# Two token routings numbered batch by batch, with scatters, clearing and loads rearranged

**Trace summary.** One profiled execution on the slowest core, in us unless ns is written; L12 is line 12 of the kernel. 1 busy time (PEld: TensorE's weight loads), 2 busy tenths in 40 slices (PEclk: granted clock), 3 DMA queues, 4 the chain that ended last, 5 costly groups with the idle time before them and its releaser, 6 DMA issues. The chain is left out here.

```text
span 1706.5 us, 36583 instructions
## 1 busy us (share of the span) xinstructions
PE 1444.2 (85%) x11476; PEld 1213.1 (71%) x11476; DVE 1129.4 (66%) x2983; ACT 790.1 (46%) x1631; POOL 791.5 (46%) x909
## 2 busy tenths in 40 slices
PE   2438999999999986999991649881999999996999
PEld 2424555555555556999991547770999999996999
DVE  6356667666766644677675954450888888874777
ACT  3403655666565654656561425550444444431222
POOL 5133666666666642555552017774344444442110
PEclk9999999999999997999996559995999999997999
DMA  6968767766777716888873722223766776632231
GB/s 173 233 175 209 183 180 185 183 177 176 189 179 180 183 47 203 250 251 250 249 216 124 226 81 85 84 80 101 234 211 217 216 222 212 214 130 94 84 87 57
DMA packets 195111, 291.49 MB, mean 171 GB/s; under 512 B 22832, under 2 KB 150320, under 8 KB 195024
## 3 DMA queue, kind: packets, MB, share of 16 engines
q1 hardware_dynamic: 169152, 223.36, 46.9%
q0 software_dynamic: 25872, 67.05, 12.8%
HBM read 193.43 MB, written 79.07 MB: 160 GB/s over the span
## 5 line engine op out<-in xcount | busy, mean ns | idle before, releaser
L773 POOL DMA_INDIRECT rows_out<-experts_y,experts_target x282 | 289.5, 1027 | 331.7 <-DVE experts_y L725 180.4
L1181 DVE TENSOR_REDUCE att_maxima<-att_bank_s 128x2 f32<-128x512 f32 (+1 forms) x384 | 257.5, 687 | 136.5 <-PE att_bank_s L927 136.5
L802 POOL DMA_INDIRECT rows_in<-xn,routing_slot x256 | 246.5, 963 | 114.8 <-issue 64.3
L594 PE MATMUL experts_y_ps<-experts_pack,experts_hT 128*128 128x128 f32 x2256 | 274.6, 275 | 0.0
L594 PEld LDWEIGHTS experts_y_ps<-experts_pack,experts_hT 128*128 128x128 f32 x2256 | 264.3, 192 | 0.0
L583 PE MATMUL experts_hid_ps<-experts_x_high,experts_w_high 128*128 128x256 f32 x844 | 251.5, 298 | 0.0
L583 PE MATMUL experts_hid_ps<-experts_x_low,experts_w_high 128*128 128x256 f32 x844 | 239.4, 284 | 0.0
L583 PE MATMUL experts_hid_ps<-experts_x_high,experts_w_low 128*128 128x256 f32 x844 | 239.4, 284 | 0.0
L1124 ACT ACTIVATE att_probs_a<-att_bank_t 128x512 f32<-128x512 f32 x256 | 152.5, 598 | 166.5 <-PE att_bank_t L956 166.5
L956 PE MATMUL att_bank_t<-member,att_k_dense 98*128 98x512 f32 x384 | 185.1, 484 | 2.6 <-DMA member<-att_max_rows 1.5
L923 PE MATMUL att_bank_s<-member,att_q_dense 96*128 96x512 f32 x384 | 172.0, 451 | 9.1 <-DMA member<-stacks 8.2
(11 more groups left out here) (173 smaller groups left out, 2871.9 us busy)
## 6 DMA issues: line engine op xcount, KB each, us to landing
experts_pack<-in_packs SPq DMA_DIRECT2D x70, 768.0 KB
experts_pack<-in_packs SPq DMA_DIRECT2D x71, 578.0 KB
member<-stacks SPq DMA_DIRECT2D x256, 96.0 KB
experts_tok<-rows_in SPq DMA_DIRECT2D x141, 132.0 KB
stacks<-att_parts SPq DMA_DIRECT2D x64, 256.0 KB
att_q_dense<-stacks SPq DMA_DIRECT2D x32, 384.0 KB
att_k_dense<-stacks SPq DMA_DIRECT2D x32, 384.0 KB
rows_in<-zero POOLq DMA_DIRECT2D x9, 1056.0 KB, 14.9
```

The source lines that it names most:

```text
L594: last = nc.tensor.matmul(y_ps[j % 2][:, s, :], hT[j % 2][:, c, s * P:(s + 1) * P], wp(j)[:, o + c * D:o + (c + 1) * D], start=(c == 0), s ...
L773: nc.gpsimd.indirect_dma_start(rows_out, at, y[j % NY][:, s, :], None).then_inc(y_out[j % NY], 16)
L802: nc.gpsimd.indirect_dma_start(rows, at, xn[:, t, :], None).then_inc(scattered, 16)
L1181: nc.vector.reduce_max(maxima[s % 2][:, t, members[0]:members[-1] + 1, g], bank_s[u % 3][:].rearrange("p (m k) -> p m k", m=len(members)), ...
```

**Timings so far.**

| what | value |
|---|---|
| time, median of 3 runs | 1710.15 us (1708.83 to 1710.93) |
| profiled execution | 1708.15 us, span 1706.5 us |
| mean granted TensorE clock | 0.943 |
| TensorE matmul busy | 1444.2 us (85%) |
| VectorE busy | 1129.4 us (66%) |
| ScalarE busy | 790.1 us (46%) |
| GpSimd busy | 791.5 us (46%) |
| indirect scatters to `rows_in` (line 802) | 256, 246.5 us busy |
| clearing transfers (line 1522) | 9 of 1056 KB |

**Computes.**

```
xn = layernorm(x)
# layer 0: causal attention with 16 heads of 8 columns, with biases
# and 8 experts, top 2 by logit, softmax over the two logits
x = x + causal_attention(xn) + sum_k w_k * (gelu(xn @ W1[e_k].T + b1) @ W2[e_k].T + b2)
xn = layernorm(x)
# layer 1: attention with one head of 128 columns, no mask
# and 7 routed experts, top 2, and one shared expert, all gated (silu)
x = x + attention(xn) + swiglu_shared(xn) + sum_k w_k * swiglu[e_k](xn)
```

**Patch.** Each expert gets a region of 8192 + 256 rows of `rows_in`, so a slot no longer depends on how many tokens the experts ahead of it have. Slots are given out for 16 tiles at a time, inside the loop over the groups (`choose`, `count`, `number`). A running count per expert is kept in `taken`. The table of tiles then holds a first row as well as an expert (`row_of_tile`). In place of the clearing transfers, two scatters of zeros per expert and two for the spare tile write the rows behind each expert's last token. Normalised rows are written to `xn` directly, without a copy by DMA. The group loads move from GpSimd's queue to SyncE's, in one program order with the stores of the turned rows. Of layer 1's scatters 48 are issued in the routing stage. Of the four `member` buffers of layer 0 VectorE now clears two at the start of the routing stage and two at the start of attention. The sizes are `many` = 16 tiles, `size` = 8 tiles and `groups` = 8.

```diff
-ROWS = FT * (NT0 + 1)
+REGION = TOKENS + FT
...
+        nc.vector.tensor_tensor(self.spare_of_lane[:], const[:, C_TB:C_TB + n].unsqueeze(2).to_broadcast([P, n, FT // P]),
+                                const[:, C_LANE:C_LANE + FT // P].unsqueeze(1).to_broadcast([P, n, FT // P]), ALU.add)
+        nc.vector.tensor_scalar(jump, self.padded[:], -1.0, float(REGION), ALU.mult, ALU.add)
...
-        nc.vector.tensor_copy(self.expert_of_tile[:], expert_f)
+        nc.vector.tensor_copy(self.expert_of_tile[:], expert_f[0:1, :])
+        chained(nc.vector.tensor_tensor(passed[:, :, 0:E - 1], passed[:, :, 0:E - 1],
+                                        jump[:, 0:E - 1].unsqueeze(1).to_broadcast([P, n, E - 1]), ALU.mult))
+        chained(nc.vector.reduce_sum(row, passed[:, :, 0:E - 1], AX.X))
+        chained(nc.vector.tensor_tensor(row, row, const[:, C_TB:C_TB + n], ALU.add))
+        chained(nc.vector.tensor_scalar(to_spare, row, -1.0, float(E * REGION), ALU.mult, ALU.add))
+        chained(nc.vector.tensor_tensor(to_spare, to_spare, passed[:, :, E - 1], ALU.mult))
+        chained(nc.vector.tensor_tensor(row, row, to_spare, ALU.add))
+        nc.vector.tensor_copy(self.row_of_tile[:], row[0:1, :])
+        chained(nc.vector.scalar_tensor_tensor(self.slot_of_lane[:], row.unsqueeze(2).to_broadcast([P, n, FT // P]), float(tag),
+                                               const[:, C_LANE:C_LANE + FT // P].unsqueeze(1).to_broadcast([P, n, FT // P]),
+                                               ALU.add, ALU.add))
...
+            def choose(b, i):
+                tiles = slice(many * b, many * (b + 1))
+                wide = lambda a: a.unsqueeze(2).to_broadcast([P, many, E])
+                rev = const[:, C_REV:C_REV + E].unsqueeze(1).to_broadcast([P, many, E])
+                dve.wait_ge(logit_read, 2 * b + 2)
+                for top, hot in ((top1, kept1[i]), (top2, kept2[i])):
+                    these = logits[:, tiles, :] if hot is kept1[i] else base[:]
+                    chained(nc.vector.reduce_max(top[:, tiles], these, AX.X))
+                    chained(nc.vector.tensor_tensor(score[:], these, wide(top[:, tiles]), ALU.is_ge))
+                    chained(nc.vector.tensor_tensor(score[:], score[:], rev, ALU.mult))
+                    chained(nc.vector.reduce_max(first[:], score[:], AX.X))
+                    chained(nc.vector.tensor_tensor(hot[:], score[:], wide(first[:]), ALU.is_equal))
+                    if hot is kept1[i]:
+                        chained(nc.vector.scalar_tensor_tensor(base[:], hot[:], -3.0e38, logits[:, tiles, :], ALU.mult, ALU.add))
+                nc.vector.tensor_tensor(hits[i][:], kept1[i][:], kept2[i][:], ALU.add).then_inc(hits_ready, 1)
+            def number(b, i):
+                tiles = slice(many * b, many * (b + 1))
+                dve.wait_ge(counts_ready, b + 1)
+                chained(nc.vector.tensor_tensor(base[:], rank_ps[i][:, 0:many, :],
+                                                taken[:, 0:E].unsqueeze(1).to_broadcast([P, many, E]), ALU.add))
+                chained(nc.vector.tensor_tensor(taken[:, 0:E], taken[:, 0:E], rank_ps[i][:, many, :], ALU.add))
+                for k, hot in enumerate((kept1[i], kept2[i])):
+                    chained(nc.vector.tensor_tensor(score[:], base[:], hot[:], ALU.mult))
+                    chained(nc.vector.reduce_sum(first[:], score[:], AX.X))
+                    nc.vector.tensor_copy(routing.slot[k][:, tiles], first[:])
+                    nc.vector.tensor_scalar(xn[:, tiles, F_SLOT + k], first[:], float(tag), None, ALU.add)
+                    last = nc.vector.tensor_scalar(xn[:, tiles, F_SHIFT + k], const[:, C_TOK + many * b:C_TOK + many * (b + 1)],
+                                                   float(k), None, ALU.add)
+                    if k == 0:
+                        chained(last)
+                last.then_inc(slots_ready, 1)
+                dve.wait_ge(slots_ready, b + 1)
+            for member, semaphore in zero_first:
+                nc.vector.memset(member[:].bitcast(F32), 0.0).then_inc(semaphore, 1)
+            for t in range(groups + 4):
+                if live(t): take_group(t, t % 2)
+                if live(t - 1): inverse_root(t - 1, (t - 1) % 2)
+                if live(t): moments(t, t % 2)
+                if t == 3:
+                    if const_loaded is not None:
+                        dve.wait_ge(*const_loaded)
+                    chained(nc.vector.tensor_copy(taken[:], const[:, C_RUN:C_RUN + E + 1]))
+                if live(t - 5) and t % 2: number((t - 5) // 2, (t - 5) // 2 % 2)
+                if live(t - 3): keep_logits(t - 3, (t - 3) % 2)
+                if live(t - 3) and t % 2 == 0: choose((t - 4) // 2, (t - 4) // 2 % 2)
...
+            nc.vector.tensor_tensor_scan(ends[:], const[:, C_ONE:C_ONE + E], padded[:], 0.0, ALU.mult, ALU.add)
+            chained(nc.vector.tensor_tensor(routing.pad_slot[:], taken[:].unsqueeze(2).to_broadcast([P, E + 1, FT // P]),
+                                            const[:, C_LANE:C_LANE + FT // P].unsqueeze(1).to_broadcast([P, E + 1, FT // P]), ALU.add))
...
-                    sp.wait_ge(xn_ready, g)
-                    sp.dma_start(xn[:, bass.ds(size * (g - 1), size), 0:D], xn_now[1 - i][:]).then_inc(xn_kept[1 - i], 16)
...
+            def load_group(g, i):
+                if results is None:
+                    dst, src = x[:, size * g:size * (g + 1), :], x_in[size * P * g:size * P * (g + 1), :]
+                    src = src.rearrange("(t p) d -> p t d", p=P)
+                else:
+                    wait(sp, added, g - 1)
+                    dst, src = got[i][:], results[0][TOP * size * P * g:TOP * size * P * (g + 1), :]
+                    src = src.rearrange("(t p k) d -> p t k d", p=P, k=TOP)
+                sp.dma_start(dst, src).then_inc(group_in[g], 16)
+            def keep_turned(g, i):
+                sp.wait_ge(xnT_ready, g + 1)
+                sp.dma_start(xnT[:, size * P * g:size * P * (g + 1)], xnT_now[i][:]).then_inc(xnT_kept[i], 16)
+            for g in range(2):
+                load_group(g, g)
+            for t in range(2, groups + 2):
+                if live(t): load_group(t, t % 2)
+                keep_turned(t - 2, t % 2)
...
-            for i in range(2):
-                load_group(0, i)
-            with pool.Fori(1, groups // 2) as turn:
-                for i in range(2):
-                    load_group(turn, i)
-            background(pool, xnT_ready, groups)
+            background(pool, slots_ready)
...
-                wait(act, xn_kept[i], 16 * turn)
                 for t in range(size):
-                    last = nc.scalar.activation(xn_now[i][:, t:t + 1, :], x[:, bass.ds(size * g + t, 1), :], ACT.Identity,
+                    last = nc.scalar.activation(xn[:, size * g + t, 0:D], x[:, size * g + t, :], ACT.Identity,
...
+            for t in range(groups + 2):
+                if live(t - 1): normalise(t - 1, (t - 1) % 2)
+                if live(t):
+                    act.wait_ge(moments_ready, 6 * t + 6)
+                    wait(act, stats_ready, 6 * (t - 1))
+                    nc.scalar.activation(root[t % 2][:], var[t % 2][:], ACT.Sqrt).then_inc(root_ready, 1)
+                if live(t - 2): take_turned(t - 2, t % 2)
...
+            def count(b, i):
+                pe.wait_ge(hits_ready, b + 1)
+                wait(pe, slots_ready, b - 1)
+                for t in range(many):
+                    n = many + 1 - t
+                    nc.tensor.matmul(rank_ps[i][:, t:, :], const_bf[:, C_ONE:C_ONE + P], hits[i][:, t, :].unsqueeze(1).to_broadcast([P, n, E]),
+                                     start=(t == 0), stop=False, skip_group_check=True)
+                nc.tensor.matmul(rank_ps[i][:, 0:many, :], const_bf[:, C_TRI:C_TRI + P], hits[i][:], start=False, stop=True,
+                                 skip_group_check=True).then_inc(counts_ready, 1)
...
+                r = sp.value_load(routing.row_of_tile[0:1, bass.ds(i, 1)], min_val=0, max_val=rows_in.shape[0] - FT)
+                sp.dma_start(tok[j][:], rows_in[bass.ds(r, FT), :].rearrange("(s p) d -> p s d", p=P)).then_inc(tile_in[j], 16)
...
+                nc.vector.tensor_tensor(away[:], tok[j][:, :, F_SHIFT:F_SHIFT + TOP], spare.unsqueeze(2).to_broadcast([P, S, TOP]),
+                                        ALU.subtract).then_inc(target_step, 1)
                 nc.vector.tensor_tensor(match[:], tok[j][:, :, F_SLOT:F_SLOT + TOP], mine.unsqueeze(2).to_broadcast([P, S, TOP]),
                                         ALU.is_equal).then_inc(target_step, 1)
...
-        if first == 0 and rows_zeroed is not None:
-            pool.wait_ge(*rows_zeroed)
         for n in range(first, end):
             t, k = divmod(n, TOP)
-            at = bass.IndirectOffsetOnAxis(ap=routing.slot[k][:, t:t + 1], axis=0)
-            nc.gpsimd.indirect_dma_start(rows, at, xn[:, t, :], None).then_inc(scattered, 16)
```

(128 more changed lines are left out.)

111 lines of the change are left out of this document (38 added, 73 removed).

**Estimate beforehand.** The prediction took layer 1's attention as bound by GpSimd at its end, then by compute after the change, and experts by TensorE. Its terms, 15 + 4 + 4 = +23 us, gave 1733 us, range 1698 to 1758.

**After the run.** The edit cost 1.2% of the run time.

The changed kernel takes 1731.30 us (median of 3 runs, 1728.07 to 1734.02) against 1710.15 us: a ratio of 1.0124, with a 95% interval of 1.0094 to 1.0153. Its profiled execution took 1731.3 us, with a span of 1729.6 us against 1706.5 us.

The account below looks back on a forecast made before the run.

Parts of the forecast that it names:

- the largest term: Layer 1's routing: group loads exposed behind stores in SyncE's order, about 17.5 us per group instead of 8.5; loses 39 us.
- Attention of layer 1: 24 us back: Layer 1's attention: 96 scatters left take 121 us, less than about 137 us of compute, which sets the end; gains 24 us.
- Routing of layer 1: 39 us lost: Layer 1's routing: five exposed loads delay numbering batch 0 some 27 us; 48 scatters end it near 1057 us against 1018.
- Layer 0, up to the first scores: +4 us predicted: Layer 0's routing: order roughly cancels the gains; two VectorE memsets ahead of attention's first step add about 4 us.
- Layer 0, end of attention: +4 us predicted: End of layer 0's attention: the last scatters of padding follow the last addition, about +4 us.
- The way out that the prediction named: Both routings: order costs only 3 us per load, layer 0 gains 15 us; ends near 1690 us; chance of faster 0.25.

**Why the prediction was right, and where its terms were off.**

**The cause.** The kernel became slower (1710.15 to 1731.30 us) because, in both routings, SyncE issues the load of a group only behind the store of the turned rows of three groups earlier, and those rows exist only once the statistics of the group just ahead are done. VectorE then waits for five loads in each routing, 23.9 us in all in layer 0 and 32.3 us in layer 1. In layer 1 about 16.3 us pass from one group's additions to the next, against about 8.5 us before. With the loads issued ahead of the stores, and nothing else changed, the kernel took 1691.39 us beside 1704.20 us for the kernel before: a ratio of 0.9926, where the change has 1.0124. VectorE's waits for those five loads were gone in both routings, and what is left of the change is a gain. The order costs 20.5 us in the routing of layer 0 (first projection at 105.8 us against 85.3 us) and 21.0 us in layer 1 (146.5 against 125.5 us from the first load to that of attention). The reverse holds as well: the kernel before with its loads put in that queue took 1792.04 us beside 1704.20 us. That is more than the change gave; there the store of the normalised rows stands in that queue too.

**The total, 23 us predicted and 21 measured (23.1 us of span), is nearer than its terms.** The misses cancel: +3.5 us in layer 1's routing, +1.2 us in its attention, -6.3 us up to layer 0's first scores, +4.1 us where layer 0's attention ends, and -2.4 us in the other stretches. The mechanism of the largest term held; that the sum came out to 2 us was luck.

The Trainium skill says in "DMA: Bandwidth & Descriptors", section "Issuing engines are not separate DMA queues", that transfers started by any engine run on the same 16 DMA engines and interleave. The traces agree that the move to SyncE did little to a transfer itself (6.2 us to landing before, 5.9 us after). What changed is which instructions stand in front of its issue.

**Attention of layer 1: 24 us back.** The prediction took GpSimd's last scatter as the end of attention in the kernel before, and expected the 96 scatters left there (48 having been issued in the routing stage, 16 of padding added) to fit inside about 137 us of compute. The compute took 144.9 us (1061.0 to 1205.9 us) and the scatters ended 23 us ahead of it. Gain measured: 22.8 us, from 187.8 to 165.0 us between attention's first load and the experts' first result. With none of layer 1's scatters issued in the routing stage the kernel took 1769.69 us, since 144 scatters of 1.26 us outlast the compute.

**Routing of layer 1: 39 us lost.** Measured: 42.5 us. The prediction had 17.5 us per group; it was 16.3 us. It let the 48 early scatters end the stage near 1057 us, which is 146.2 us behind the stage's first load in the kernel before; measured from its own first load the stage took 146.5 us. The 3.5 us come from the other side: it took 1018 us for the end of that stage in the kernel before, and it was 1014.8 us. The parts, by the trace: up to VectorE's last copy of logits the stage took 87.0 us before and 128.2 us after, and 95.6 us with the loads ahead. So 32.6 us are the loads, which agrees with the 32.3 us of waits. The other 8.6 us up to that copy were not in the prediction; choosing and numbering the experts by batches now sits in VectorE's loop. Behind the last logits the numbering alone shrank from 17.0 to 10.2 us (predicted about 10 us of gain, measured 6.8), and the early scatters then hold the stage for 8.1 us (18.3 us, against 10.2 us with none issued in that stage).

**Why the loads ahead give back 21.0 us there and not 32.6.** The 48 scatters begin when batch 0 is numbered and take 60.7 us (995.3 to 1056.0 us). With the loads ahead the compute ends sooner, while GpSimd ends when its scatters do: the stretch behind the last logits grows to 29.9 us. The other 11.6 us of the loads' cost stay hidden behind that.

**Layer 0, up to the first scores: +4 us predicted, -2.3 us measured.** This is the step that missed, in two terms that nearly cancel. The prediction let the queue's order balance what the routing gains. In fact the first projection came 12.7 us earlier (118.5 to 105.8 us) in spite of the 20.5 us of the order, so the rest of the change saves about 33 us there. Behind the last logits it saves 11.3 us (24.9 to 13.7 us), where the numbering by batches leaves less to do. Up to the last logits it saves 21.9 us (93.6 to 71.7 us with the loads ahead). The kernel before has two long stalls there, and the changed kernel has neither:

```profile
25.04 13.87 POOL L1514 MEMSET member<- 128x4096 f32 x4
...
26.53 12.55 DVE L264 TENSOR_SCALAR route_newton<-route_newton 128x8 f32<-128x8 f32 x1
...
76.68 3.18 ACT L370 ACTIVATE route_xn_now<-x,route_shift,route_rstd 128x128 f32 x8 [21.04 <-DMA xn<-route_xn_now]
```

A VectorE instruction with a median of 0.17 us took 12.55 us once, while GpSimd cleared the four buffers. Later ScalarE waited 21.04 us for the copy of rows by DMA, and VectorE 19.68 us for ScalarE, while the clearing transfers kept the DMA engines busy (a share of 1.03 from 60 to 70 us). The change drops both kinds of transfer and takes the clearings off GpSimd. Part of what that saves goes to work that now sits in VectorE's loop. No run tells the parts of the change apart; these stalls are read from the trace. Then 10.4 us of the 12.7 us were lost again: two memsets with the gaps ahead of them take 8.5 us of VectorE (104.57 to 113.11 us), and completing the routing takes 7.0 us (113.03 to 120.03) instead of 4.4 us (117.18 to 121.56). The prediction had 4 us for all that.

**Layer 0, end of attention: +4 us predicted, +8.1 us measured.** Four scatters follow GpSimd's last addition (up to 645.2 us), and each expert tile now needs one more value read before its load. With five scatters in each step of attention instead of four, so that none follows that addition, the gap shrank by 6.5 us; of the other 1.6 us the value read is a likely cause, not a tested one. But the steps took 13.0 us longer in all, and the kernel took 1739.52 us (ratio 1.0216).

**The way out that the prediction named.** It said that the time would end near 1690 us if the order cost only 3 us per load and layer 0 gained 15 us from its lighter traffic. Without the order's cost layer 0 did gain, 33 us up to its first projection. The order cost 32.3 us of waits in layer 1 alone, 6.5 us per load. With the order repaired the kernel took 1691.39 us.

**What to carry to other kernels.**

When a load moves to another engine's queue, look at what stands before it there: an instruction that waits for work of the present group turned a prefetch into a wait here. Put loads that wait only for a free buffer ahead of stores that wait for results, and check it by the time from one load to the next in the trace. Work moved forward into an earlier stage gives back time only if it also ends within that stage: the 48 scatters saved 45.6 us in attention and took 7.3 us from routing, and with the loads issued ahead they held the routing longer still (29.9 us behind its last logits, against 10.2 us without them). No run tried fewer of them there. When work is added to an engine with idle time, look at what its other instructions now run beside.

**What the runs showed of the hardware.**

Some VectorE instructions took much longer while GpSimd worked. In the kernel before, one on 128x8 elements took 12.55 us instead of its median of 0.17 us while GpSimd cleared four buffers (25.04 to 38.91 us). In layer 0's attention GpSimd was idle for over a third of the time (busy 62.8 of 100 us from 300 us on). Yet a fifth scatter per step, which takes 1.26 us with its issue, shifted two maskings onto a VectorE instruction on 128x32 elements. That instruction took 1.16 us instead of 0.30 us on average, TensorE waited about 0.5 us per step for what VectorE made next, and from the first scores to the last addition it took 13.0 us longer. The link between the maskings and that instruction is read from the traces; no run isolates it.

One scatter issued while VectorE was clearing a buffer took 4.71 us instead of 0.96 us. GpSimd's timeline of the kernel after:

```profile
109.77 4.71 POOL L813 DMA_INDIRECT rows_in<-xn,routing_slot  x1 [0.30 <-issue]
```

VectorE's second memset ran from 109.64 to 113.11 us. The same scatter took 4.69 to 4.70 us in the three other variants of the changed kernel that were traced. The Trainium skill ("SBUF — State Buffer", section "SBUF: two separate sides") says that GpSimd cannot write a DMA's descriptors while a VectorE instruction in a two-port mode holds the port pair that both share. No run here shows that this memset is such an instruction, and the scatters at 105.88, 107.21 and 108.51 us began under the first memset (105.37 to 108.84 us) and took 1.02, 0.99 and 0.96 us. So the cause of the 4.71 us stays open.
